# The order of VectorE's work in the last chunk step of a retention and expert-routing kernel

## The diff under test

On VectorE, the odd heads of chunk 7's second sequence are normalised ahead of chunk 6's token statistics; chunk 6's choice moves behind gate 0; gates 1 and 2 follow it, then the placing of chunk 6's tokens, then gate 3, and chunk 6's normalisation moves behind all four gates. On TensorE, the ranks of chunk 6 (and the wait beside them) move from ahead of the projection of chunk 7 to between its second and third pair. No instruction is added or removed.

```diff
                 turn_z(n, n - 1, False)
-                rank_tokens(n - 1, bankA)
-                pe.wait_ge(rank_read, n - 1)
                 for j in range(4):
+                    if j == 2:
+                        rank_tokens(n - 1, bankA)
+                        pe.wait_ge(rank_read, n - 1)
                     mm = project_out_pair(n, j)
...
                 add_residual(n - 1)
+                normalise_heads(n, 1, range(1, H, 2))
                 token_stats(n - 1)
-                normalise_heads(n, 1, range(1, H, 2))
+                gate(n, 0)
                 choose(n - 1)
-                gate(n, 0)
+                gate(n, 1)
+                gate(n, 2)
+                place_tokens(n - 1, bankA, True)
+                gate(n, 3)
                 normalise_tokens(n - 1)
-                gate(n, 1)
-                place_tokens(n - 1, bankA, True)
-                gate(n, 2)
-                gate(n, 3)
                 scale_rows(n - 1, True)
                 add_last_residual(n)
```

## The computation

```python
def _L0_attn_ref(x, ...):            # on _layernorm(x)
    q, k = _rotary(x @ Wq.T), _rotary(x @ Wk.T)     # 8 heads of 64
    v, g = x @ Wv.T, x @ Wg.T                       # 8 heads of 128; gate, 1024 wide
    scores = q k^T * D ** -0.5 * decay              # causal, a decay per head
    o = scores @ v
    o = (o - mean) * rsqrt(var + EPS) * gn_weight + gn_bias   # per head
    return (o * silu(g)) @ Wo.T
x = x + _L0_attn_ref(_layernorm(x))

def _moe_forward(x, ...):            # on _layernorm(x)
    assign = argmax(x @ centroids.T)                # one expert per token
    xn = layernorm(x) * ln_g[e] + ln_b[e]
    h = relu(xn @ W1[e] + b1[e])
    y = x + h @ W2[e] + b2[e]
x = x + _moe_forward(_layernorm(x))
```

## The kernel as it stood

| | |
|---|---|
| time, median of 3 runs | 300.63 us (299.14 to 300.71) |
| the profiled execution | 300.44 us, its span 298.4 us |
| TensorE busy | 276.6 us (93%) |
| VectorE busy | 226.8 us (76%) |
| GpSimd busy | 173.0 us (58%) |
| ScalarE busy | 163.0 us (55%) |
| chain that ended last | TensorE 68%, issue 11%, GpSimd 9%, VectorE 3%, transfers 3%, ScalarE 3% |

### One profiled run, no edit

One profiled execution on the slowest core, in us unless ns is written; L12 is line 12 of the kernel. 1 busy time (PEld: TensorE's weight loads), 2 busy tenths in 40 slices (PEclk: granted clock), 3 DMA queues, 4 the chain that ended last, 5 costly groups with the idle time before them and its releaser, 6 DMA issues.

```text
span 298.4 us, 7507 instructions
## 1 busy us (share of the span) xinstructions
PE 276.6 (93%) x2457; PEld 256.7 (86%) x2457; DVE 226.8 (76%) x786; ACT 163.0 (55%) x380; POOL 173.0 (58%) x198
## 2 busy tenths in 40 slices
PE   0799989999999999999999999999899898999990
PEld 0768978999998899899899989999898798999990
DVE  2589988887877796887869687877478718999990
ACT  3833485477349725854773495357465034666630
POOL 3064725851986397379729855972668711555552
PEclk9999999999999999999999999999999889999997
DMA  7999999999910001000000000010001023233300
GB/s 229 353 411 386 425 403 386 384 386 384 314 43 2 0 2 38 0 0 18 18 0 0 36 0 0 3 40 0 2 0 40 36 79 112 83 108 98 107 20 0
DMA packets 19212, 36.90 MB, mean 124 GB/s; under 512 B 2273, under 2 KB 8548, under 8 KB 18800
## 3 DMA queue, kind: packets, MB, share of 16 engines
q1 hardware_dynamic: 17680, 33.33, 31.5%
q0 software_dynamic: 1504, 3.22, 3.0%
HBM read 15.08 MB, written 21.92 MB: 124 GB/s over the span
## 4 chain that ended last, share of the span: by engine, by line
PE 68%; issue 11%; POOL 9%; DVE 3%; DMA 3%; ACT 3%; SPq 1%; POOLq 0%; DVEq 0%
PE bankU L715 10%; PE bankA L696 8%; POOL out L439 7%; PE bankU L710 5%; PE bankU L654 5%; PE bankA L679 2%; PE bankB L679 2%; PE bankB L724 2%; PE bankA L592 2%; PE bankC L724 2%; PE bankC L592 2%; PE bankA L594 2%; PE bankC L594 2%; PE bankC L593 2%; PE bankA L593 2%
## 5 line engine op out<-in xcount | busy, mean ns | idle before, releaser
L335 POOL TENSOR_TENSOR yT<-yT,sg 128x512 f32<-128x512 f32 x28 | 35.5, 1291 | 43.1 <-ACT yT L484 43.1
L467 ACT ACTIVATE z<-bankU,small 128x128 f32<-128x128 f32 x124 | 45.6, 488 | 26.8 <-POOL small L324 26.8
L319 POOL TENSOR_TENSOR small<-small,half_row 128x8 f32<-128x8 f32 (+3 forms) x34 | 41.6, 1224 | 23.7 <-DVE small L928 11.3
L439 POOL DMA_INDIRECT out<-sg,w_raw x23 | 22.3, 971 | 30.9 <-DVE sg L1188 30.6
L925 DVE BATCH_NORM_STATS2 st_u<-bankU 128x6 f32<-128x128 f32 x128 | 26.9, 282 | 14.4 <-PE bankU L715 14.4
L484 ACT ACTIVATE yT<-bankU,gn 128x256 f32<-128x256 f32 x64 | 30.1, 575 | 14.2 <-PE bankU L654 14.2
L715 PE MATMUL bankU<-v_sb,prob 128*128 128x128 f32 x256 | 32.6, 281 | 0.0
L715 PEld LDWEIGHTS bankU<-v_sb,prob 128*128 128x128 f32 x256 | 29.9, 191 | 1.8
L574 ACT ACTIVATE qkT<-w 128x512 f32 x23 | 14.5, 629 | 26.4 <-PE bankU L850 16.3
L329 POOL TENSOR_TENSOR rot_q<-rot_q,rot_sin 128x512 f32<-128x512 f32 x16 | 20.5, 1282 | 12.6 <-DVE rot_sin L919 12.6
L1176 DVE TENSOR_SCALAR sg<-bankU,b_cur 128x128 f32<-128x128 f32 x92 | 25.9, 343 | 1.6 <-PE bankU L850 0.7
(11 more groups left out here) (216 smaller groups left out, 749.3 us busy)
## 6 DMA issues: line engine op xcount, KB each, us to landing
bucket<-fill SPq DMA_DIRECT2D x8, 2112.0 KB, 21.0
w<-in_w SPq DMA_DIRECT2D x2, 2048.0 KB, 21.5
w_raw<-bucket SPq DMA_DIRECT2D x23, 132.0 KB, 2.1
w_raw<-in_wqkvg SPq DMA_DIRECT2D x3, 512.0 KB, 4.7
cst<-in_constants SPq DMA_DIRECT2D x1, 1536.0 KB, 9.5
bucket<-fill SPq DMA_DIRECT2D x1, 924.0 KB, 20.9
x_all<-in_x SPq DMA_DIRECT2D x2, 384.0 KB, 7.5
cst<-in_constants SPq DMA_DIRECT2D x1, 768.0 KB, 6.3
```

The costliest lines, as they stand in the source:

```text
L319: return pool.tensor_tensor(out_ap, in_ap, half_row[:, 0:in_ap.shape[1]], ALU.pow)
L335: pool.tensor_tensor(y, y, sg[:, ds(n % 2, 1), 2 * j:2 * j + 2, :].rearrange("p a h n -> p (a h n)"), ALU.mult).then_inc(y_done, 1)
L439: pool.indirect_dma_start(out=out.rearrange("b t d -> (b t) d"), in_=eout[:, k % RING, :], in_offset=None, out_offset=bass.IndirectOffsetO ...
L467: a = act.activation(z[:, b, h * V:(h + 1) * V], bankU[b][h % 2][:, (h // 2) * V:(h // 2 + 1) * V], ACT.Identity, scale=rs_u[:, b, h:h + 1 ...
```

## On the chip

The kernel now needs 0.89% more time.

The changed kernel takes 302.44 us (median of 8 runs, 301.93 to 303.38) against 299.94 us (298.64 to 300.74) for the kernel before, measured beside it. The ratio is 1.0089, 95% interval 1.0066 to 1.0113: slower by 2.0 to 3.4 us. The forecast was 302.7 us, slower. Three executions that took far longer (324.15 and 324.44 us of the kernel before, 963.84 us of one variant) count in no ratio here.

A forecast was written before the change was run, and what follows sets the result against it. VectorE and GpSimd were taken to set the last step's end together: gaps growing from 0.58 to 2.55 us, plus some 0.3 for the sum of rows, send chunk 6's rows 2.2 us later, giving 302.7 us, range 301.2 to 303.7.

The forecast's parts named there:

- the sum is one of VectorE's gaps: On VectorE's way to chunk 6's rows: no work is removed, only reordered, and gaps grow from 0.58 to 2.55 us.
- the turned heads: Chunk 7's heads turned on TensorE, which filler work holds: they and gate 0's input come at most 0.2 us earlier.
- a third gap: VectorE waits 0.9 us for chunk 6's ranks, which stand behind two projection pairs on TensorE and come at 229.7 us.
- the choice ought to lie in the wait for gate 0's input: On VectorE ahead of gate 0: a second gap of 0.9 us where the choice (1.4 us) used to lie.
- the heads, now first, wait 0.75 us for their scale: On VectorE after chunk 6's residual, ending at 220.95 us: GpSimd's scale comes only at 221.69, so the heads wait 0.75 us.
- GpSimd's sum of rows: On GpSimd before chunk 6's rows leave: 1.25 us from 231.2, ends at 232.5 after VectorE's scaled rows, adding some 0.3 us.
- nothing behind has slack: Behind chunk 6's rows (the plan, the experts): nothing can take up the 2.2 us by which those rows leave later.
- The rival that TensorE's later end of chunk 7's projection set the time: Follow-up theory on TensorE: the later end of chunk 7's projection, not VectorE's gaps, sets the end; no chance given.

## Afterwards

### Why the prediction was right

The time was forecast at 302.7 us and measured at 302.44, and the mechanism held in the main; three of its steps missed in size or in part. The main cause of the slowdown is that VectorE runs its instructions in program order, and the change sets work that is ready (chunk 6's choice) behind work that is not (gate 0's input), while on TensorE the ranks, which VectorE needs next, stand behind two pairs of the projection. VectorE's idle time on the way to chunk 6's rows rose from 0.58 to 2.49 us, chunk 6's rows left for memory 2.34 us later, and chunk 7's, the last of the step, 2.31 us later (both counted from the start of chunk 6's residual on VectorE). With the choice and the ranks both put back, and the rest of the change kept, the rows left only 0.36 us later than before and the kernel took 300.85 us, a ratio of 1.0016 (0.9991 to 1.0041) against 1.0089 (1.0066 to 1.0113) for the whole change.

Point by point:

- **That the sum is one of VectorE's gaps, 0.58 us before and 2.55 after.** Right in the main: 2.49 us, which is 1.91 of the 2.34. The single gaps were forecast at 0.75, 0.9 and 0.9 us and measured at 0.77 (the heads' scale), 0.62 (gate 0's input) and 1.10 (the ranks). The first was read from a row; the other two miss by 0.28 and 0.20 us in opposite directions. The forecast's sums do not quite meet: the gaps and 0.3 us give 2.27, but its own times (the sum of rows ends at 232.5, and 0.87 us pass before the transfer) give 233.4 and not 233.0, 2.5 us later and not 2.2.
- **That the turned heads come at most 0.2 us earlier, since filler matmuls hold TensorE.** Too small. These heads are what TensorE turns into gate 0's input. Counted from the start of chunk 6's residual, gate 0 began at 5.21 us before (225.74 less 220.53) and at 4.75 after (224.64 less 219.89), 0.46 us earlier. The turn itself started at 3.42 us before and at 3.06 after. The row of the filler ended at 223.75, 0.2 us ahead of the turn before, and the turn was taken to be free to use only that; but the ends of pipelined matmuls are modelled, and after the change the turn starts at 222.95, ahead of the end that is shown for the filler, 223.11 (221.75 and 1.36). So a modelled end is no floor for what follows it.
- **That the ranks behind two pairs give a third gap.** Right, and the largest single cost. Put back ahead of the projection alone, they gave 1.18 us to chunk 6's rows. Moved alone in the kernel before, they made a wait of 1.70 us where there had been none, and the rows left 1.26 us later.
- **That the choice ought to lie in the wait for gate 0's input.** Right: put back there alone it gave 0.49 us. It gave no more because the ranks then bound, with a wait of 1.39 us.
- **That the heads, now first, wait 0.75 us for their scale.** Right as a gap, but it is no cost of the change: with the heads behind the statistics again the rows left 0.38 us later still, as the wait for gate 0's input grew from 0.62 to 1.82 us. With the choice and the ranks put back it is the one gap left, 0.77 us where there had been 0.58, and the rows leave 0.36 us later; how much of that the heads' place costs and how much the normalisation's, no run separates.
- **That GpSimd's sum of rows takes 1.25 us and ends last, for another 0.3 us.** Wrong. It took 0.72 us and ended at 231.37, ahead of VectorE's scaled rows at 231.66, which released the transfer as before. In its place stand 0.43 us (2.34 less 1.91) of VectorE's own, which the forecast left out. At the new waits an instruction no longer overlaps the next: the statistics took 1.64 us from first start to last end, where 1.50 us had passed before the next instruction started. The normalisation took 0.63 us to the start of the scaled rows, which need it, where 0.51 us had passed before a gate started. The scaled rows took 1.05 us instead of 0.94. What the sum of rows does cost lies there: with the ranks moved alone it had long ended, and the scaled rows took 0.48 us. But it cost that in both kernels, so little of it (0.11 us) is in the difference. The two errors, 0.3 us too much and 0.43 us left out, nearly cancel, which is luck.
- **That nothing behind has slack.** Right in effect, for another reason in part. In the trace of the kernel before, the first expert slot did not wait for its rows: they landed from the bucket at 244.81 us, and the slot's first turn on TensorE started at 246.07, behind 34 filler matmuls. Those start when VectorE has placed chunk 7's tokens, which moved as much as the rows did, so the delay passed on whole: from the last transfers' start to the first output row it was 14.30 us before and after.

The rival that TensorE's later end of chunk 7's projection set the time fell. With the ranks back ahead, the projection ended only 0.30 us earlier and the last rows left 1.16 us earlier; with both back the two numbers are 1.33 and 1.93 us.

**The size is in part luck.** The forecast lies 2.1 us above the 300.63 us that the kernel before had shown in three executions; the median measured beside the changed kernel was 299.94, so the measured difference is 2.5 us. That median lies between two groups: four executions of the kernel before took 298.64 to 299.25 us and four 300.63 to 300.74, while the changed kernel's eight took 301.93 to 303.38. Against the upper group it is 1.8 us slower, against the lower 3.4, and every execution of it took longer than any of the eight. In the 28 executions measured beside the variants the two groups show again: 18 with a mean granted clock of 0.987 to 0.989 and a median of 300.55 us, and 10 with 0.994 or 0.995 and 298.91. Compared within such groups, the kernel with both parts put back is 0.40 us slower (0.985 to 0.992) and 0.26 us slower (0.993 and 0.994), which goes with the 0.36 us of its trace.

What stays open: the spans of the two profiled executions differ by 1.6 us and their times by 2.42; what lies outside the span (2.04 and 2.86 us) is not shown in the trace. Over the changed kernel's eight executions it is 1.78 to 2.86 us, so the 2.86 is an extreme. Where the 1.6 us between the two groups arise is shown only in part (last section).

### What to carry to other kernels

Where an in-order engine carries two strands of work, the order is judged by what is ready at each wait: put ready work (here a choice of 1.4 us) in front of an instruction whose input is still under way, not behind it. When one engine's small result (here two rank matmuls) is wanted by another, count what is queued in front of it on the producing engine; with two projection pairs there the consumer waited 1.1 to 1.7 us. And a gap at one place need not be a cost: undo the part alone before it is blamed, as the same wait may turn up at the next instruction. Look at the single executions before two medians are compared: a median between two groups hides what each of them says.

### What the runs showed of the hardware

**GpSimd's sum of rows took 1.25 or 0.72 us, by what VectorE did beside it.** The same operation took 1.25 us in the kernel before, where it ran (228.44 to 229.69) beside a gate of VectorE that multiplies two tensors from SBUF. It took 0.72 us in the changed kernel, beside scaled rows that read one tensor from SBUF, and 0.73 us with the ranks moved alone, when VectorE was idle. The timeline of GpSimd in that last run:

```profile
227.41 0.73 POOL L373 TENSOR_TENSOR rows<-x,z 128x256 f32<-128x256 f32 x1
```

The Trainium skill, page "SBUF — State Buffer", section "Who interferes with whom", says that a VectorE instruction with two SBUF inputs contends with a GpSimd instruction that reads SBUF. The 1.25 us beside a gate agree.

**VectorE's scaled rows took 0.94 or 1.05 us beside that sum, and 0.48 us without it.** The sum runs from 228.44 to 229.69 us in the kernel before and the scaled rows from 229.02 to 229.96; in the changed kernel it is 230.65 to 231.37 and 230.61 to 231.66. With only the ranks moved in the kernel before, the sum had ended at 228.14, and VectorE's timeline has the scaled rows at 0.48 us:

```profile
229.96 0.48 DVE L1039 TENSOR_SCALAR rows<-z,small 128x128 f32<-128x128 f32 x2
```

The same section of the Trainium skill's page "SBUF — State Buffer" says that an instruction with one SBUF input is free of this contention only outside the modes that use both ports, and that a `tensor_scalar`, which the scaled rows are, can enter them. The three durations go with that; which mode the instructions ran in, no trace here shows.

**TensorE's granted clock fell to its lower level in the filler ahead of the experts, and it cost about 1 us.** The windows of TensorE: stretch, its length, busy us and instructions, granted clock, share of transfers, GB/s. First the kernel before, then the changed kernel, then the one with the ranks back ahead of the projection.

```profile
236.00:238.00 2.00, 1.26 (x7) 0.78 0.00 0
238.00:240.00 2.00, 2.00 (x12) 0.50 0.18 68
240.00:242.00 2.00, 2.00 (x17) 0.87 0.19 68
```
```profile
238.00:240.00 2.00, 1.58 (x9) 0.69 0.00 0
240.00:242.00 2.00, 2.00 (x11) 0.50 0.18 68
242.00:244.00 2.00, 2.00 (x19) 0.96 0.18 68
```
```profile
238.00:240.00 2.00, 1.41 (x12) 1.00 0.00 0
240.00:242.00 2.00, 2.00 (x20) 1.00 0.18 68
```

At 0.50 (1.2 GHz) 11 or 12 of the filler's records fall into 2 us, at 1.00 (2.4 GHz) 20. TensorE had been idle for 1.26 us (before) and 1.94 us (after) ahead of it, but also for 1.32 us in the third kernel, where the clock did not fall, and for only 0.82 us with the ranks moved alone, where it fell to 0.52; so idle time alone does not tell them apart. The filler's 68 records and the first slot's turn, on TensorE's timeline, in the kernel before and in the third:

```profile
236.74 9.48 PE L772 MATMUL bankD<-cst 128*128 128x128 f32 x68 [1.26 <-DVE route L975]
246.07 0.27 PE L841 MATMUL bankA<-cst,w_raw 128*128 128x128 f32 x1
```
```profile
238.59 7.86 PE L772 MATMUL bankD<-cst 128*128 128x128 f32 x68 [1.32 <-DVE route L975]
246.69 0.33 PE L841 MATMUL bankA<-cst,w_raw 128*128 128x128 f32 x1 [0.24 <-DMA w_raw<-bucket]
```

The filler takes 9.48 us in the first and 7.86 in the third. In the first it holds back the experts beyond the landing of the rows; in the third the turn waits for the rows. From the last transfers' start to the first output row it is 14.30 us in the first and 13.26 us in the third; in all six traces with the fall it is 14.30 or 14.31. The fall need not belong to a program, as one kernel's executions differ in their mean clock: of the kernel with the ranks back ahead, nine of twelve executions had a mean granted clock of 0.993 to 0.995, as the traced one (0.994), and a median of 300.32 us, and three had 0.983 and one of 302.08 us. The kernel before had 0.994 or 0.995 in only 10 of 28. Against the kernel before at 0.994 and 0.995 that kernel is 1.41 us slower, where its last transfers leave 1.15 us later; so the time that it gained beyond its 1.16 us goes with more of its executions at the higher mean. The mean does not sort every kernel's times: with only the ranks moved, five executions at 0.993 or 0.994 have a median of 300.99 us and seven at 0.990 to 0.992 one of 300.82. A filler sized to the shorter wait was not tried. The Trainium skill, page "TensorE: Matmul & The Clock Gate", section "What's actually happening", gives the same two levels, 1.2 and 2.4 GHz, and says that there is no level between. The trace agrees where a stretch is whole: 0.50 and 1.00; the 0.69, 0.87 and 0.96 above are means over 2 us.

**The first projection speeds up at a different matmul from trace to trace.** On TensorE's timeline, first before, then after:

```profile
13.82 0.41 PE L592 MATMUL bankC<-xT_hi,w_hi 128*128 128x256 f32 x1
```
```profile
13.73 0.28 PE L592 MATMUL bankC<-xT_hi,w_hi 128*128 128x256 f32 x1
```

The same matmul takes 0.41 us in one and 0.28 in the other, with the granted clock shown as 1.00 in both. The first rotation on VectorE then starts at 15.33 instead of 16.07 us, and that 0.74 us stays (chunk 6's residual at 219.89 and 220.53). All four traces with the ranks behind the second pair show the early rise and the three with them ahead do not, but each is one execution. The times lean to a lasting gain. Against the 18 executions of the kernel before at 0.987 to 0.989, the six of the changed kernel at 0.989 and 0.990 are 1.9 us slower, where the last step alone would give 2.31 us and with the earlier opening 1.67. The kernel with the ranks moved alone is 0.4 us slower (its median against that of the same 18), where the two would give 1.41 and 0.63. Against the whole medians the changed kernel's 2.5 us leave no such room. So whether the early rise belongs to the program or to chance stays open.
